# A graph layer on one core: the join between the stages with extra matmuls and another order, and the first stage's transfers in another order

## The chip, the cores and the metric

The kernel runs on one core of one Trainium2 chip, in one launch. The metric is the device time of one execution in microseconds; a kernel's time is the median of several runs. The engines are named as in the profile: PE is TensorE, PEld its weight loads, DVE VectorE, ACT ScalarE, POOL GpSimd, SP SyncE, which here only asks for transfers.

## The reference

The input is x, 6250 nodes by 256 channels in float32, and 106,250 edges (src, dst) sorted by dst.

```python
edge_index = jnp.stack([src, dst])
xn = _layernorm(x, axis=-1)
x = x + gnn(xn, edge_index, W, a_src, a_dst) + mix(xn[None], Wqkv, Wout, bout)[0]
x = x + ffn(_layernorm(x, axis=-1)[None], gate_w, gate_b, w1, b1, w2, b2, gamma, beta)[0]
```

`gnn` is graph attention with 8 heads of 32 channels: for each node a softmax over its incoming edges, and the weighted sum of the projected sources. `mix` is linear attention over all nodes: q, k, v of 8 heads of 64, k and v normalized, `out = q (k^T v) / n`, and an output projection with a bias. `ffn` is a mixture of experts: a gate picks 2 of 16 experts for each node, the two gate values go through a softmax, each expert is `relu(x w1 + b1) w2 + b2` with 512 hidden channels; then x + moe is normalized with gamma and beta.

## The kernel before, in words

The nodes lie in 49 tiles of 128 rows, the tiles in 7 groups of G = 7. There are five stages, each a block of code for every engine, and semaphores order the engines inside a block.

**Stage one** normalizes x and projects it. Tile by tile, ScalarE normalizes (`norm`), TensorE transposes (`turn`), ScalarE copies the transposed tile from PSUM into one of four buffers xnT (`move_in`), TensorE projects (`project`), and ScalarE and VectorE weight the result and split it into three bfloat16 parts of a table. SP's queue, in program order: seven loads of x (`x_in`, 0.9 MB each, the last in two pieces), two small loads of list ends behind the first, then for each tile a store of its transposed xnT (128 KB, `xnT_d`, semaphore `kept`), and among these the stores of the table, each for seven tiles. `move_in` of tile t waits for the store of tile t - 4, which used the same buffer. ScalarE's queue loads W, a_src and a_dst, then kv_raw (1 MB), wout_raw and wq (0.5 MB each); TensorE's `weights` step, six times from tile 8 on, transposes kv_raw and wout_raw. POOL makes eight shifted copies each of the dst and the src lists in DRAM (`dst_win`, `src_win`), and later gathers windows from them; the src copies come behind the tile counts.

**The edge stage** gathers table rows for the edges and sums them by one-hot matmuls, and computes the dense part of `mix` beside it.

**The join** adds x, the graph part and the `mix` part, normalizes the sum, computes the gate and sends every row to a slot of its two experts. All engines run the same loop over groups, in program order:

- VectorE, for group g: `sweep(g, g+1)` joins the seven tiles of the next group, four instructions a tile, the last of which adds TensorE's `mix` from PSUM and signals `x1_ready`. `spread_of(g+1)` takes the variance. `choose(g)` reads the gate logits of group g, finds the two best experts, signals `e_in` (ScalarE then takes the Exp of the gap) and `both_ready` (TensorE then counts ranks), waits for the sends of the group before (`sent`, since they read stage_x), reads the ranks, computes the slots and signals `meta_ready` to POOL; then waits for the Exp and computes the shares. `invert(g+1)` turns the root of ScalarE into the scale and signals `scaled`.
- ScalarE, for group g: waits for `scaled`, then `normed` for each tile writes row2 of the group, and between these it copies the transposed tiles (row2T, L1645). Then it takes the root for the next group (`root`), stages four tiles (`stage_`: three copies of row2, two into stage_x and one into work), takes the Exp, and stages three more. Root and Exp lie in different tables, which ScalarE loads anew each time.
- TensorE, for group g and tile i: `turn`, `mix` of tile i + 2 of the next group, `gates` of tile i - 1; at the end the first two `mix` of the group after next, and `rank`. `mix` of a tile waits for the join of the tile two before it, whose PSUM bank it takes.
- POOL: `send(g)` waits for `meta_ready`, then issues 14 indirect DMAs, two for each tile, each tile after it is staged.
- SP loads x and xnT again, tile by tile, then a broadcast of b2 (2 MB).

Behind the groups VectorE computes a plan of expert tiles, and TensorE runs WARM matmuls of 512 columns on b2 that nobody reads, while POOL's last sends land. **The expert stage** runs 114 tiles through their experts, and **the combine stage** adds each node's two results and normalizes.

Of the kernel before, what the change touches and what calls it, by code (L numbers as in the profile page):

```python
# [7 lines left out]
P = 128  # L8
# [38 lines left out]
G = 7  # L47
# [99 lines left out]
def build(nc, x, src, dst, gnn_W, a_src, a_dst, Wqkv, Wout, bout, gate_w, gate_b, w1, b1, w2, b2,  # L147
          gamma, beta, out):
    ctx = ExitStack()
    with ctx:  # L150
# [87 lines left out]
        with ab:  # L238
# [46 lines left out]
            wx_in, w_in = early_sem("wx_in"), early_sem("w_in")  # L285
# [20 lines left out]
            with nc.Block() as block:  # L306
                @block.sync
                def _(sp):
                    full, whole = (ETILES - 1) * P, (ETILES - 1) // P
                    for g in range(GROUPS):  # L310
                        tiles = G if g < GROUPS - 1 else G - 1
                        sp.dma_start(acc[:, g * G:g * G + tiles, 0:C],
                                     x[g * G * P:(g * G + tiles) * P, :].rearrange("(t p) c -> p t c", p=P)).then_inc(x_in[g], 16)
                        if g == 0:
                            sp.wait_ge(padded, 1)
                            last_of = dst[0:full].rearrange("(t e) -> t e", e=P)[:, P - 1:P]
                            left = ETILES - 1 - whole * P
                            with nc.allow_non_contiguous_dma(reason="830 numbers"):
                                sp.dma_start(ends[:, 0:whole].unsqueeze(2),
                                             last_of[0:whole * P, :].rearrange("(c p) e -> p c e", p=P)).then_inc(ends_in, 16)  # L320
                                sp.dma_start(ends[0:left, whole:whole + 1], last_of[whole * P:ETILES - 1, :]).then_inc(ends_in, 16)
                    sp.wait_ge(last_zero, 1)
                    sp.dma_start(acc[0:LAST, TILES - 1, 0:C], x[(TILES - 1) * P:N, :]).then_inc(x_in[GROUPS - 1], 16)
# [9 lines left out]
                    for t in range(TILES):  # L333
                        sp.wait_ge(xnT_ready, t + 1)
                        sp.dma_start(xnT_d[t, :, :], xnT[:, t % 4, :]).then_inc(kept[t % 4], 16)
                        if t == 2:
                            sp.wait_ge(wext_ready, 1)
                            sp.dma_start(wext_d.rearrange("c p e -> p c e"), wext[:, :, :]).then_inc(wext_kept, 16)
# [14 lines left out]
                    sp.wait_ge(wext_kept, 16)  # L353
                    sp.wait_ge(table_out, 16 * stores)
# [86 lines left out]
                def _(pe):  # L441
# [23 lines left out]
                    def weights(f):  # L465
                        if f == 0:
                            pe.wait_ge(w_in, 48)
# [36 lines left out]
                def _(act):  # L504
# [3 lines left out]
                    act.dma_start(kv_raw, Wqkv[INNER:3 * INNER, :].rearrange("(r p) c -> p r c", p=P)).then_inc(w_in, 16)  # L508
                    act.dma_start(wout_raw, Wout.rearrange("(r p) c -> p r c", p=P)).then_inc(w_in, 16)
                    act.dma_start(wq[:, :, :], Wqkv[0:INNER, :].rearrange("(r p) c -> p r c", p=P)).then_inc(w_in, 16)  # L510
# [774 lines left out]
        with ExitStack() as stage2:  # L1285
# [10 lines left out]
            with ExitStack() as stage:  # L1296
# [99 lines left out]
                WARM = 9  # L1396
# [5 lines left out]
                with nc.Block() as block:  # L1402
# [87 lines left out]
                    def _(pe):  # L1490
# [32 lines left out]

                        pe.wait_ge(preset, 1)
# [10 lines left out]
                        def group(g, left):  # L1535

                            for i in range(G):
                                turn(g, i)
                                if left > 0 and i + 2 < G:
                                    mix(g + 1, i + 2)  # L1540
                                if i > 0:
                                    gates(g, i - 1)
                            gates(g, G - 1)
                            if left > 1:
                                mix(g + 2, 0)
                                mix(g + 2, 1)
                            rank(g)
# [69 lines left out]
                    def _(act):  # L1617
# [19 lines left out]
                        def group(g, more):  # L1637
# [3 lines left out]
                            for i in range(G):  # L1641
                                if i + 2 < G:
                                    normed(g, i + 2)
                                act.wait_ge(row2_turned, g * G + i + 1)
                                act.copy(row2T[:, i % 2, :], bank[2 + i % 2][:, 0:C]).then_inc(row2T_ready, 1)  # L1645
                            if more:
                                root(g + 1)
                            stage_(g, range(G // 2 + 1))
                            act.wait_ge(e_in, g + 1)
                            act.activation(gap[:, :], gap[:, :], ACT.Exp).then_inc(e_out, 1)  # L1650
                            stage_(g, range(G // 2 + 1, G))

                        root(0)
                        group(0, True)
                        with act.Fori(1, GROUPS - 1) as g:
                            group(g, True)
                        group(GROUPS - 1, False)
# [74 lines left out]
                    def _(dve):  # L1732
# [68 lines left out]
                        def choose(g):  # L1801
# [28 lines left out]
                            if not starts(g):  # L1830
                                for i in range(G):
                                    dve.wait_ge(sent[i], 32 * g + COUNTED)
                            for q in range(2):
                                chosen.go(dve.tensor_copy(stage_x[:, :, q, C], dest[:, :, q]))
# [11 lines left out]
                            chosen.done(dve.tensor_copy(slot[:, :, :], slot_f[:, :, :]))  # L1846
                            chosen.done(dve.tensor_scalar(dest[:, :, :], dest[:, :, :], float(2 * P * G), None, ALU.add))
                            dve.sem_inc(meta_ready, 1)

# [6 lines left out]
                            assert chosen.n == CHOICE, chosen.n  # L1856
                            chosen.at(chosen.base + CHOICE)
# [6 lines left out]
                        def group(g):  # L1864
# [3 lines left out]
                            invert(g + 1)  # L1868
# [228 lines left out]
```

## Time and profile before

| | |
|---|---|
| median of three runs | 1760.04 us (1756.75 to 1765.0) |
| profiled execution | 1757.2 us, span 1755.5 us |
| TensorE's mean granted clock | 0.935 |
| busy: PE, PEld, DVE, ACT, POOL | 1502.1, 1213.3, 821.2, 593.8, 999.1 us |
| stage one | 0 to about 144.5 us |
| edge stage | to about 1015 us |
| join | to 1237.86 us, the experts' first turn |
| experts | to about 1630 us |
| combine | to 1755.5 us |

All times of the trace count from the start of the span. A group of instructions stands in one line with its start, its time, its engine and line, what it writes and reads, and in square brackets how long its engine stood before it and what released it; "issue" means that the profile shows no releaser. A clock of 1.00 is 2.4 GHz, 0.50 is 1.2 GHz; a value between is a mean over a stretch that holds both. A float32 matmul call appears as two instructions. The profiled execution is one run; its time differs from the median of the runs by 2.8 us.

### The profile page before, as it was taken

The numbers are of one execution on the slowest core, as the hardware profiler recorded it, in microseconds if no ns is written. First come the engines' busy times: TensorE is split into PE (matmuls) and PEld (weight loads), VectorE is DVE, ScalarE is ACT, GpSimd is POOL, SyncE is SP. The second block draws the span as 40 slices with busy tenths as digits, with TensorE's granted clock in tenths as the row PEclk, the third lists the DMA queues.
The fourth block names the chain that finished last, engine by engine and source line by source line (L and its number), as shares of the span: only waits on it lengthen the run. The fifth ranks groups of instructions, "written<-read, shape, count | busy, mean of one in ns | idle before, by whom it ended". The sixth has DMA issues, their size and how long they took to land. (4 is left out here: it accounts for less than half of the span.)

```text
span 1755.5 us, 34229 instructions
## 1 busy us (share of the span) xinstructions
PE 1502.1 (86%) x9935; PEld 1213.3 (69%) x9935; DVE 821.2 (47%) x2055; ACT 593.8 (34%) x1620; POOL 999.1 (57%) x1006
## 2 busy tenths in 40 slices
PE   2896988888886899999999977764799999999977
PEld 2664645455544788877787755552799999999966
DVE  5686543444435665655555257762122222222258
ACT  1683322222221333333333126653223332333243
POOL 4365777777777777777777705556233333333212
PEclk8798999999997999999999987776899999999988
DMA  9666666666665455454555544445757567858375
GB/s 317 221 207 195 177 175 177 174 171 179 170 176 155 127 136 134 133 136 133 140 138 136 151 140 136 150 153 132 246 178 246 169 222 254 271 166 274 113 258 181
DMA packets 180095, 313.67 MB, mean 179 GB/s; under 512 B 24342, under 2 KB 119961, under 8 KB 179632
## 3 DMA queue, kind: packets, MB, share of 16 engines
q0 software_dynamic: 51872, 162.28, 32.8%
q1 hardware_dynamic: 125776, 148.21, 26.5%
q10 hardware_dynamic: 2400, 2.62, 0.5%
q8 instruction: 21, 0.34, 0.1%
q14 instruction: 26, 0.21, 0.0%
HBM read 315.57 MB, written 60.78 MB: 214 GB/s over the span
## 5 line engine op out<-in xcount | busy, mean ns | idle before, releaser
L735 POOL DMA_INDIRECT got<-table,idx x627 | 671.3, 1071 | 210.5 <-issue 151.8
L841 PE MATMUL bank<-got,onehot 128*128 128x264 bf16 x1881 | 293.7, 279 | 67.0 <-DMA got<-table,idx 65.9
L890 PE MATMUL bank<-region,kvz 128*128 128x264 bf16 x2352 | 305.9, 275 | 0.0
L1708 POOL DMA_INDIRECT moe_d<-region,goal x114 | 111.8, 981 | 296.1 <-DVE region L1930 282.0
L841 PEld LDWEIGHTS bank<-got,onehot 128*128 128x128 bf16 x1881 | 173.1, 98 | 153.8 <-DMA got<-table,idx 98.1
L890 PEld LDWEIGHTS bank<-region,kvz 128*128 128x128 bf16 x2352 | 226.6, 98 | 28.4
L1668 ACT ACTIVATE region<-bank,b1T 128x128 f32<-128x128 f32 x456 | 130.4, 368 | 327.9 <-PE bank L1580 327.9
L768 ACT CAST kvz<-bank 128x392 bf16<-128x392 f32 x256 | 124.5, 486 | 286.1 <-PE bank L879 285.3
L1930 DVE TENSOR_TENSOR region<-bank,b_bc 128x256 f32<-128x256 f32 x114 | 48.4, 425 | 328.8 <-PE bank L1590 328.8
L850 PE MATMUL bank<-kvz,region 128*128 128x512 f32 x392 | 182.5, 610 | 6.6 <-DVEq L966 6.2
L1698 POOL DMA_INDIRECT slots_x<-region,slot x98 | 97.6, 996 | 109.5 <-ACT region L1631 66.4
L1022 DVE TENSOR_TENSOR region<-iota_h,low_cols 128x512 bf16<-128x512 bf16 x128 | 89.2, 697 | 144.1 <-PE bank L879 143.2
L999 DVE TENSOR_REDUCE kv_var<-kvz 128x16 f32<-128x1024 f32 x49 | 59.8, 1220 | 187.8 <-ACT kvz L758 187.8
L850 PEld LDWEIGHTS bank<-kvz,region 128*128 128x128 f32 x392 | 72.9, 196 | 84.9 <-issue 76.5
L1023 DVE TENSOR_TENSOR region<-iota_k,key_cols 128x784 bf16<-128x784 bf16 x128 | 124.0, 969 | 0.0
L1580 PEld LDWEIGHTS bank<-region 128*128 128x128 f32 x928 | 114.9, 195 | 3.4 <-DVE region L1922 0.6
L1580 PE MATMUL bank<-region 128*128 128x128 f32 x928 | 115.4, 278 | 0.1
L994 DVE TENSOR_TENSOR onehot<-iota_h,dst_cols 128x1280 bf16<-128x1280 bf16 x66 | 93.9, 1424 | 45.1 <-PE bank L841 45.1
L1580 PEld LDWEIGHTS bank<-region,kvz 128*128 128x128 f32 x896 | 108.8, 192 | 2.9
L1580 PE MATMUL bank<-region,kvz 128*128 128x128 f32 x896 | 109.1, 275 | 0.0
L1590 PE MATMUL bank<-region 128*128 128x256 f32 x456 | 107.9, 379 | 0.0
L1590 PE MATMUL bank<-kvz,region 128*128 128x256 f32 x456 | 107.9, 379 | 0.0
(288 smaller groups left out, 2086.5 us busy)
## 6 DMA issues: line engine op xcount, KB each, us to landing
region<-in_L_ffn_w SPq DMA_DIRECT2D x115, 512.0 KB
kvz<-in_L_ffn_w SPq DMA_DIRECT2D x113, 512.0 KB
region<-slots_x SPq DMA_DIRECT2D x114, 128.5 KB, 3.5
region<-xnT_d SPq DMA_DIRECT2D x98, 128.0 KB, 2.4
region<-moe_d SPq DMA_DIRECT2D x24, 512.0 KB, 5.0
got<-table,idx POOLq DMA_INDIRECT x627, 3.3
table<-region SPq DMA_DIRECT2D x6, 1386.0 KB, 5.5
xnT_d<-xnT SPq DMA_DIRECT2D x49, 128.0 KB
```

The source lines that it names most:

```text
L735: pool.indirect_dma_start(got[:, i, :, :].rearrange("p q c -> p (q c)"), None, table, bass.IndirectOffsetOnAxis(ap=idx[:, u, i:i + 1], axis=0)
L768: act.copy(pair_counts[u][:, :, 2 * QUAD * s:2 * QUAD * (s + 1)], bank[2 + s % 2][:, 0:2 * KEYS].rearrange("p (t n) -> p t n", t=TILES)).t ...
L841: m = pe.matmul(bank[u][:, 0:ROW], onehot[:, i, :], got[:, i, q, :], start=i == 0 and q == 0, stop=i == SLICES - 1 and q == PARTS - 1)
L850: m = pe.matmul(to[:, :], kv_x[:, b, c * P:(c + 1) * P], wkvT[:, c, o:o + INNER], start=c == 0, stop=c == 1)
L890: m = pe.matmul(bank[4 + u][:, 0:ROW], pair_counts[u][:, t, :], parts[:, t, q, :], start=t == 0 and q == 0, stop=t == TILES - 1 and q == P ...
L994: dve.tensor_tensor(onehot[:, a:z, :], over(iota_h[:, :], z - a), spread(dst_cols[:, bass.ds(j * SLICES + a, z - a)], P), ALU.is_equal).th ...
L1023: dve.tensor_tensor(key_hot[:, m % 2, :, :], over(iota_k[:, :], 4), spread(key_cols[:, at], KEYS), ALU.is_equal).then_inc(hot_ready, 1)
L1580: m = pe.matmul(bank[2 + b][:, f * P:(f + 1) * P], w1_s[i][:, c, f * P:(f + 1) * P], inT[:, b, c * P:(c + 1) * P], start=c == 0, stop=c == 1)
L1590: m = pe.matmul(bank[4 + b][:, 0:C], hid[:, b, f, :], w2_s[i][:, f, :], start=f == 0, stop=f == FC - 1)
L1668: a = act.activation(hid[:, b, f, :], bank[2 + b][:, f * P:(f + 1) * P], ACT.Relu, bias=b1T[:, bass.ds(e * FC + f, 1)])
L1698: pool.indirect_dma_start(slots_x, bass.IndirectOffsetOnAxis(ap=slot[:, q, i:i + 1], axis=0), stage_x[:, i, q, :], None, bounds_check=SLOT ...
L1708: pool.indirect_dma_start(moe_d, bass.IndirectOffsetOnAxis(ap=goal[:, m, :], axis=0), res[:, m % 4, :], None, bounds_check=2 * TILES * P - ...
```

## The change

In stage one SP loads three groups of x, then kv_raw and wout_raw, which leave ScalarE's queue; the other four groups of x follow the xnT stores of tiles 1, 8, 15 and 22, and wq that of tile 12. TensorE's `weights` waits for two transfers instead of three, and SP waits for wq at the end of the stage.

In the join, TensorE runs ten matmuls of 256 columns (`keep_going`), whose result nobody reads, between the turn of a group's first tile and the next `mix`, in all groups but the last. ScalarE stages three tiles before the root and two between root and Exp; the last two it stages in the next group, between that group's `normed` steps. VectorE runs `invert(g+1)` inside `choose(g)`, behind `both_ready` and ahead of the ranks; it waits for the Exp and computes the shares before the slots are copied; the wait for `sent` moves behind this, ahead of the slot copy, and `meta_ready` is signalled after the slot copy and the two copies of dest into stage_x. WARM is 22 instead of 9.

```diff
@@ stage one, SP
+                    def load_x(g):
                         tiles = G if g < GROUPS - 1 else G - 1
                         sp.dma_start(acc[:, g * G:g * G + tiles, 0:C], ...).then_inc(x_in[g], 16)
+                        if g == GROUPS - 1:
+                            sp.wait_ge(last_zero, 1)
+                            sp.dma_start(acc[0:LAST, TILES - 1, 0:C], x[(TILES - 1) * P:N, :]).then_inc(x_in[g], 16)
+                    SOON = 3
-                    for g in range(GROUPS):
+                    for g in range(SOON):
+                        load_x(g)
...
-                    sp.wait_ge(last_zero, 1)
-                    sp.dma_start(acc[0:LAST, TILES - 1, 0:C], x[(TILES - 1) * P:N, :]).then_inc(x_in[GROUPS - 1], 16)
+                    sp.dma_start(kv_raw, Wqkv[INNER:3 * INNER, :].rearrange("(r p) c -> p r c", p=P)).then_inc(w_in, 16)
+                    sp.dma_start(wout_raw, Wout.rearrange("(r p) c -> p r c", p=P)).then_inc(w_in, 16)
...
                         sp.dma_start(xnT_d[t, :, :], xnT[:, t % 4, :]).then_inc(kept[t % 4], 16)
+                        if t % G == 1 and t // G + SOON < GROUPS:
+                            load_x(t // G + SOON)
+                        if t == 12:
+                            sp.dma_start(wq[:, :, :], Wqkv[0:INNER, :].rearrange("(r p) c -> p r c", p=P)).then_inc(wq_in, 16)
...
+                    sp.wait_ge(wq_in, 16)
@@ stage one, TensorE and ScalarE
-                            pe.wait_ge(w_in, 48)
+                            pe.wait_ge(w_in, 32)
-                    act.dma_start(kv_raw, ...).then_inc(w_in, 16)
-                    act.dma_start(wout_raw, ...).then_inc(w_in, 16)
-                    act.dma_start(wq[:, :, :], ...).then_inc(w_in, 16)
@@ join, TensorE
-                WARM = 9
+                WARM = 22
+                        def keep_going(n):
+                            for _ in range(n):
+                                pe.matmul(bank[5][:, 0:C], ident[:, :], gamma_bc[:, :], start=True, stop=True)
...
                                 turn(g, i)
+                                if i == 0 and left > 0:
+                                    keep_going(10)
                                 if left > 0 and i + 2 < G:
                                     mix(g + 1, i + 2)
@@ join, ScalarE
-                        def group(g, more):
+                        SOON, LATER = G // 2, G - 2
+                        def group(g, first, more):
                             act.wait_ge(scaled, g + 1)
                             normed(g, 0)
                             normed(g, 1)
                             for i in range(G):
+                                if not first and LATER + i < G:
+                                    stage_(g - 1, (LATER + i,))
                                 if i + 2 < G:
                                     normed(g, i + 2)
...
+                            stage_(g, range(SOON))
                             if more:
                                 root(g + 1)
-                            stage_(g, range(G // 2 + 1))
+                            stage_(g, range(SOON, LATER))
                             act.wait_ge(e_in, g + 1)
                             act.activation(gap[:, :], gap[:, :], ACT.Exp).then_inc(e_out, 1)
-                            stage_(g, range(G // 2 + 1, G))
...
+                        stage_(GROUPS - 1, range(LATER, G))
@@ join, VectorE, choose(g)
                             dve.sem_inc(both_ready, 1)
-                            if not starts(g):
-                                for i in range(G):
-                                    dve.wait_ge(sent[i], 32 * g + COUNTED)
-                            for q in range(2):
-                                chosen.go(dve.tensor_copy(stage_x[:, :, q, C], dest[:, :, q]))
+                            if not last_group:
+                                invert(g + 1)
                             dve.wait_ge(ranked, g + 1)
...
-                            chosen.done(dve.tensor_copy(slot[:, :, :], slot_f[:, :, :]))
-                            chosen.done(dve.tensor_scalar(dest[:, :, :], dest[:, :, :], float(2 * P * G), None, ALU.add))
-                            dve.sem_inc(meta_ready, 1)
                             dve.wait_ge(e_out, g + 1)
...
+                            if not starts(g):
+                                for i in range(G):
+                                    dve.wait_ge(sent[i], 32 * g + COUNTED)
+                            chosen.go(dve.tensor_copy(slot[:, :, :], slot_f[:, :, :]))
+                            for q in range(2):
+                                chosen.go(dve.tensor_copy(stage_x[:, :, q, C], dest[:, :, q]))
+                            dve.wait_ge(ch_dve, chosen.base + chosen.n)
+                            dve.sem_inc(meta_ready, 1)
+                            chosen.done(dve.tensor_scalar(dest[:, :, :], dest[:, :, :], float(2 * P * G), None, ALU.add))
...
                             choose(g)
-                            invert(g + 1)
```

## Rows read from the trace of the kernel before

**Rows 1.** By stage: stretch, length, busy of PE...POOL, clock, DMA share, GB/s.

```profile
0.00:144.50 144.50, 93.50 (x444) 71.74 (x444) 100.62 (x312) 82.37 (x256) 64.61 (x82) 0.86 0.73 250
...
1015.00:1237.86 222.86, 134.31 (x677) 108.33 (x675) 133.65 (x600) 107.72 (x275) 99.47 (x108) 0.75 0.51 148
```

**Rows 2.** Order of time, a middle join group: start, us, instruction [idle before <-releaser].

```profile
1101.80 0.37 ACT L1645 COPY kvz<-bank 128x256 f32<-128x256 f32 x1 [0.24 <-PE bank L1511]
...
1102.19 1.28 ACT L1623 ACT_TABLE_LOAD   x1
...
1103.60 0.70 ACT L1630 COPY region<-kvz 128x256 f32<-128x256 f32 x2
...
1106.20 0.28 DVE L1828 TENSOR_TENSOR both<-one 128x112 bf16<-128x112 f32 x1
...
1111.53 1.58 ACT L1634 ACTIVATE kvz<-acc,off,rs 128x256 f32 x3
...
1112.26 0.68 PE L1511 MATMUL bank<-ident,kvz 128*128 128x128 f32 x2 [5.22 <-ACT kvz L1634]
...
1112.67 0.42 DVE L1764 TENSOR_TENSOR acc<-kvz,bank 128x256 f32 x1
...
1113.15 1.22 PE L1501 MATMUL bank<-bout_bc,ident 128*128 128x256 f32 x2 [0.21 <-DVE acc L1764]
...
1125.69 0.37 ACT L1645 COPY kvz<-bank 128x256 f32<-128x256 f32 x1 [0.25 <-PE bank L1511]
```

**Rows 3.** Two half-microsecond stretches of the same group, columns as above.

```profile
1107.50:1108.00 0.50, 0.00 (x0) 0.00 (x0) 0.43 (x3) 0.50 (x1) 0.00 (x0) 0.92 0.00 0
...
1118.00:1118.50 0.50, 0.50 (x3) 0.46 (x2) 0.00 (x0) 0.00 (x0) 0.25 (x1) 0.84 0.84 184
```

**Rows 4.** Order of time, the join's first group.

```profile
1043.62 0.70 PE L1501 MATMUL bank<-bout_bc,ident 128*128 128x256 f32 x2 [0.36 <-DVE acc L1764]
...
1053.84 0.37 ACT L1645 COPY kvz<-bank 128x256 f32<-128x256 f32 x1 [0.25 <-PE bank L1511]
```

**Rows 5.** Order of time, stage one: SP's loads, tile pipeline, POOL's copies.

```profile
2.62 24.26 SPq L312 DMA_DIRECT2D acc<-in_x  x6
...
44.42 0.37 ACT L525 COPY xnT<-bank 128x256 f32<-128x256 f32 x1 [7.02 <-issue]
...
44.84 1.25 PE L461 MATMUL bank<-wext,xnT 128*128 128x264 f32 x2 [5.73 <-ACT xnT L525]
...
56.17 3.94 POOL L405 DMA_DIRECT2D src_win<-src_rows  x8
...
68.89 0.37 ACT L525 COPY xnT<-bank 128x256 f32<-128x256 f32 x1 [2.62 <-DMA xnT_d<-xnT]
```

**Rows 6.** Busy time in two stretches of stage one.

```profile
35.00:40.00 5.00, 4.11 (x12) 2.88 (x12) 2.20 (x12) 1.29 (x4) 1.33 (x1) 0.50 1.05 352
...
40.00:45.00 5.00, 0.16 (x1) 0.16 (x1) 0.10 (x1) 0.58 (x3) 0.18 (x1) 0.50 0.57 199
```

**Rows 7.** Order of time, and stretches, from the warm-up to the experts.

```profile
1214.28 9.37 PE L1604 MATMUL bank<-b_bc,ident 128*128 128x512 f32 x18
...
1217.00:1217.50 0.50, 0.50 (x3) 0.26 (x2) 0.00 (x0) 0.00 (x0) 0.50 (x1) 0.85 1.06 224
...
1227.00:1227.50 0.50, 0.00 (x0) 0.00 (x0) 0.00 (x0) 0.00 (x0) 0.50 (x1) 0.89 0.80 123
...
1237.86 1.12 PE L1571 MATMUL bank<-ident,region 128*128 128x128 f32 x4 [14.21 <-DMA region<-slots_x]
```

**Rows 8.** Order of time, the join's last groups: waits for sends, POOL's sends.

```profile
1159.42 0.25 DVE L1834 COPY region<-dest 128x7 f32<-128x7 f32 x2 [5.18 <-DMA slots_x<-region,slot]
...
1177.92 1.28 ACT L1623 ACT_TABLE_LOAD   x1
...
1205.63 0.25 DVE L1834 COPY region<-dest 128x7 f32<-128x7 f32 x2 [4.65 <-DMA slots_x<-region,slot]
...
1209.17 0.97 POOL L1698 DMA_INDIRECT slots_x<-region,slot  x1 [5.37 <-DVEq L1848]
```

More of the change, by code:

```diff
@@ L284, in build @@
             x_in = [early_sem(f"x_in{g}") for g in range(GROUPS)]
-            wx_in, w_in = early_sem("wx_in"), early_sem("w_in")
+            wx_in, w_in, wq_in = early_sem("wx_in"), early_sem("w_in"), early_sem("wq_in")
             copied, tail_in, tail_out = early_sem("copied"), early_sem("tail_in"), early_sem("tail_out")
@@ L507, in _ @@
                         act.dma_start(a_bc[:, q, :], a.rearrange("h d -> (h d)").partition_broadcast(P)).then_inc(wx_in, 16)
-                    act.dma_start(kv_raw, Wqkv[INNER:3 * INNER, :].rearrange("(r p) c -> p r c", p=P)).then_inc(w_in, 16)
-                    act.dma_start(wout_raw, Wout.rearrange("(r p) c -> p r c", p=P)).then_inc(w_in, 16)
-                    act.dma_start(wq[:, :, :], Wqkv[0:INNER, :].rearrange("(r p) c -> p r c", p=P)).then_inc(w_in, 16)
                     act.preload_act_table(ACT.Exp)
@@ L1645, in group @@
                                 act.copy(row2T[:, i % 2, :], bank[2 + i % 2][:, 0:C]).then_inc(row2T_ready, 1)
+                            stage_(g, range(SOON))
                             if more:
                                 root(g + 1)
-                            stage_(g, range(G // 2 + 1))
+                            stage_(g, range(SOON, LATER))
                             act.wait_ge(e_in, g + 1)
                             act.activation(gap[:, :], gap[:, :], ACT.Exp).then_inc(e_out, 1)
-                            stage_(g, range(G // 2 + 1, G))
                         root(0)
-                        group(0, True)
+                        group(0, True, True)
                         with act.Fori(1, GROUPS - 1) as g:
-                            group(g, True)
-                        group(GROUPS - 1, False)
+                            group(g, False, True)
+                        group(GROUPS - 1, False, False)
+                        stage_(GROUPS - 1, range(LATER, G))
                         e_reg = act.alloc_register("expert_act")
@@ L1855, in choose @@
                                 chosen.go(dve.tensor_copy(share_f[:, bass.ds(g * G + q * TILES, G)], duo[:, q, :]))
-                            assert chosen.n == CHOICE, chosen.n
-                            chosen.at(chosen.base + CHOICE)
+                            if not starts(g):
[7 more added lines that the diff above has]
+                            chosen.done(dve.tensor_scalar(dest[:, :, :], dest[:, :, :], float(2 * P * G), None, ALU.add))
+                            assert chosen.n == CHOICE + (0 if last_group else INVERT), chosen.n
+                            chosen.at(chosen.base + chosen.n)
                         share_f = share[:, :, :].rearrange("p q t -> p (q t)")
```

## The prediction

> **What bounds the kernel now.** I read the table by stages first, then the order of time inside the two stages that the change touches, then the granted clock in half-microsecond stretches. The change touches stage one (0 to 144.5 us) and the join (1015 to 1237.9 us) [rows 1]; the edge stage between them and the expert and combine stages behind them keep their instructions, except for more warm-up matmuls ahead of the experts. In the join TensorE is busy 134 of 223 us at a mean clock of 0.75, and the DMA share is 0.51: no engine is full, so a chain that goes round once for each group of seven tiles sets the time.
>
> That chain, in a middle group [rows 2]: call E the end of a group's last row2T copy, E2 = 1101.80 + 0.37 = 1102.17. ScalarE then loads the Sqrt table and takes the root, stages seven tiles and takes one Exp with its table in between; the next group's `normed` starts at 1111.53, E + 9.36. TensorE turns that tile at 1112.26. VectorE, having worked through `choose`, ends the first join of the next group at 1112.67 + 0.42 = 1113.09, and this releases the third `mix` at 1113.15, E + 10.98. From there to E3 (1125.69 + 0.37 = 1126.06) it takes 12.91 us; the period is 23.89 us. The clock fell near 1107.9 and came back near 1118.2 [rows 3], so 5.0 us of the 12.91 ran at the lower level (1.2 instead of 2.4 GHz). Group 0, where TensorE stood only 0.36 us, shows the same stretch at full clock: 1043.62 to E0 = 1053.84 + 0.37 = 1054.21, 10.6 us [rows 4].
>
> In stage one the tile pipeline waits. ScalarE stands for 7.02 us until 44.42 [rows 5]: the fifth xnT copy overwrites the buffer of the first xnT store, and SP reached that store only when its loads of x were all issued, at 2.62 + 24.26 = 26.9 us. From 40 to 45 us next to nothing computes, the clock is at 0.50 and the DMA share falls to 0.57 [rows 6]. A second such wait, 2.62 us until 68.89, follows the eight src_win copies that POOL issues from 56.17 on.
>
> **Stage one, step by step.** SP now asks for x groups 0 to 2, then kv_raw and wout_raw, and only then stores; x groups 3 to 6 follow the stores of tiles 1, 8, 15 and 22, and wq that of tile 12. Ahead of the first store lie 3 x 0.9 + 1.5 = 4.2 MB instead of 6.4, and the 2 MB on ScalarE's queue that ran beside them are gone; the three issues there came ahead of ScalarE's first work and held up nothing. Some 4 MB leave the crowded beginning, 12 us at the 352 GB/s of 35 to 40 us [rows 6]. So the first store lands well before 37.4, when ScalarE begins to wait, and the 7.02 us go. Next late is TensorE, which without the wait is busy to 39.1 (44.84 less its own idle 5.73): the product that starts at 44.84 comes 5.7 us earlier. It takes 1.25 us there at half clock, and the clock should return sooner if the work isn't broken in two; I add 1 us for it, bounds 0 and 2.
>
> Against this stands the second wait. The src_win copies start after a count that comes some 6 us earlier too, and now 0.9 MB of x, 2.6 us at that rate, stand on SP's queue just ahead of the stores that they hold up. The 2.62 us can vanish, if the stores get ahead of the copies, or double. I take half a microsecond more: 5.7 + 1 - 0.5 = 6.2 us gained; bounds 9.3 and 3.1. The pace afterwards, POOL's gathers and the table stores stay, and each x load is asked for eleven tiles ahead of its statistics. By the Trainium skill (DMA: Bandwidth & Descriptors, Queues, rings and completion order) one ring's descriptors start in order and each DMA engine takes turns between the rings, which speaks against loads inside the store stream; by it the doubled wait would stand and the stage gain 4.1 us. The wait of a small store behind big copies at 68.89 agrees.
>
> **The join, step by step.** ScalarE now stages three tiles, takes the root, stages two, takes the Exp, and leaves two stagings to the next group. One staging is (1111.53 - 1103.60 - 1.28 - 0.21)/7 = 0.92 us [rows 2]. From E: 2.76, then 1.28 + 0.21 for the root, 1.84, and 1.49 for the Exp: `normed` at E + 7.6 instead of 9.36, and the turn at E + 8.2. `invert` runs right behind `both` (1106.20 + 0.28, E + 4.3), when the root (E + 4.25) is just there; it fits into VectorE's wait for the rank and costs nothing.
>
> VectorE is not faster by it. The wait for the Exp, met at E + 7.6, now stands ahead of the slots, and behind it stand the slot copy, POOL's signal and the next sweep. After it come duo and share, 1.2 us, slot and stage_x, 0.5, and dest, 0.2 (eight small instructions with their gaps): the sweep begins at E + 9.6, the first join ends at E + 11.05, as now. POOL's signal comes at E + 9.3, some 2 us later than now; the wait for the earlier sends is met by then in the middle groups.
>
> Between the turn and the third `mix` TensorE now runs ten matmuls of 256 columns, which `mix` can't pass in its queue. Their price: the 9 warm-up calls are 18 instructions of 512 columns in 9.37 us from 1214.28 on, the clock low until 1217.13 [rows 7]; with c for one at full clock, 2.85/(2c) + 6.52/c = 18, so c = 0.44 us. A call of ten is two instructions of half that width: 0.43 us at full, 0.86 at half clock, and ten cost 4.3 to 8.6 us. The hole from the rank to the turn shrinks from 5.22 us to 3.4; the clock fell within 1 us of the rank (1112.26 - 5.22 = 1107.04), so it falls still. It returned after 2.9 us of work in the warm-up and after 5.9 in the middle group (1112.26 to 1118.2). The turn takes 0.68 at half clock, the fill starts at E + 8.9, the clock is back at E + 11.1 to 14.1, and the fill ends at E + 14.3 to 15.8 (8.9 + 8.6, less half of what is left at the return). With 10.6 us from there the period is 24.9 to 26.4, middle 25.7. What was open for a fill is 8.9 to 11.05, 2.1 us. With the clock up throughout, the fill ends at E + 12.9 and the period is 23.5.
>
> Group by group: group 0 loses the whole fill at full clock, less its 0.36 us of idle [rows 4]: +3.9. E0 to E2 took 47.96; after, 24.4 (no Sqrt table to load in group 1, so all comes 1.3 us earlier) and 25.7: +2.1. E2 to E3 +1.8. E3 to E5 took 51.8 (1177.9 less 1126.06), as VectorE stood 5.18 us until 1159.42 for sends that the load of b2 held up [rows 8]; that wait now stands behind the scale, and its end at about E + 9.5 is covered by the fill: 51.4, -0.4. In the last group POOL starts 3.5 us after the earlier sends land (1205.63 to 1209.17 [rows 8]), as rank and slots lie between; now 1.9 us less, but those sends start 2 us later, with a slower tail of stagings: +0.4. Sum +7.8, with the two ends of the clock's return +3.9 and +11.3.
>
> **The warm-up** grows from 9 to 22 calls: 26 instructions of 0.44, 11.4 us. It ended 14.2 us ahead of the first turn at 1237.86 [rows 7], so now 2.8 us ahead; the rows hide it, and if they came 3 us sooner it would begin to cost. The clock fell 3.7 us after the last of them (1223.65 to 1227.4). If it survives, the experts' beginning at half speed gains some 3 us. I take -0.5, bounds -3 and +1.
>
> Sum: 7.8 - 6.2 - 0.5 = +1.1 us. On the profiled execution's 1757.2 us (span 1755.5) this is 1758.3; the median of the three runs is 1760.04, 2.8 us above it, so I forecast 1761 us. A measurement of this kernel can tell about 0.5%, 8.8 us, from no change; this is within it.
>
> **Rivals.** First, the fill pays: the clock holds over the hole. Then E0 to E1 takes 22.3 (all 1.3 earlier) and the others 23.5: 3.9 - 2.2 - 0.4 - 4.8 + 0.4 = -3 for the join; with -7.5 for stage one and -1 for the warm-up, 1748.5. For it speaks group 0 at full clock without long holes; against it, that the fill stands behind the hole and not in it. The Trainium skill (TensorE: Matmul & The Clock Gate, Loop structure matters more than you think) has matmuls that follow each other closely keep the clock; that is this rival's rule.
>
> Second, slower: the x loads hold up the xnT stores, and ScalarE stalls behind each. Four stalls of 2.6 us less the 6.7 gained before, +3.7, with the join's +7.8 and -0.5: 1771. For it speaks the 2.62 us wait; against it the stage's mean DMA share, 0.73 [rows 1]. It decides from the point where a store lands later than four tiles after it was asked for.
>
> Third, the clock returns only when the fill is over: it ends at E + 17.5, the period is 28.1 (26.8 from E0 to E1), the join 3.9 + 6.9 + 4.2 + 4.4 + 0.4 = +20 and the kernel 1773. Against it stands the warm-up's return after 2.9 us.
>
> **Chances.** The forecast 0.61, its own range 1752 to 1769; the fill pays 0.20; loads hold the stores 0.10; slow clock 0.09. The range of 1750 to 1770 reaches into both sides and leaves out about half of the rivals. From the same cases: faster by over 0.5% 0.20, within 0.62, slower 0.18.
>
> **What would show it.** In the profile after: no wait for an xnT store near 40 us, tile 4's copy at 37 to 38 us, the edge stage some 6 us earlier. In the join, the third `mix` 14 to 16 us after E with VectorE waiting for it; periods near 25.7; E0 about 4 us later; a wait of VectorE for the sends near b2 that nothing waits for. I am wrong if the middle groups go round in under 23.9 us, or if stage one ends less than 3 or more than 9.3 us earlier.

## The result, and the profile after

The changed kernel takes 1755.19 us (median of 19 runs, 1749.56 to 1763.01) against 1760.04: a ratio of 0.9971, interval 0.9959 to 0.9982, or 5.1 us less. I had forecast 1761, a loss of 1.1 us. The gain is under the 0.5% that I called no change, but its interval (3.2 to 7.2) excludes zero, and its sign is the other one. The profiled execution has a span of 1749.7 us against 1755.5.

First the two stages. The rows give length, busy time of TensorE, its weight loads, VectorE, ScalarE and POOL, then clock, DMA share and GB/s; the boundaries are the first product of the edge stage and the first expert tile, as in [rows 1]. The two stretches of five microseconds answer to [rows 6].

```profile
0.00:134.41 134.41, 89.13 (x444) 66.51 (x444) 100.61 (x312) 81.92 (x256) 64.81 (x82) 0.93 0.79 268
35.00:40.00 5.00, 5.00 (x26) 4.35 (x25) 4.13 (x18) 3.70 (x13) 1.51 (x1) 0.71 0.77 269
40.00:45.00 5.00, 4.95 (x31) 3.89 (x31) 4.02 (x14) 4.01 (x15) 2.88 (x3) 1.00 0.45 133
1000.75:1231.67 230.92, 169.82 (x824) 136.46 (x821) 134.15 (x600) 107.55 (x275) 99.80 (x108) 0.84 0.51 143
```

Stage one is 10.1 us shorter, and its stretch at 40 us, empty before, is full of work at the upper clock. The last row also holds the 11 us before the join's first mix; from that mix (before: 1026.06, after: 1011.80) to the first expert tile (1237.86, 1231.67) it is 211.8 us before and 219.9 after. The pair of profiles adds up like this, in us, to the first gather, to the first mix, to the first expert tile, and to the end:

| | stage one | edge | join | experts, combine | span |
|---|---|---|---|---|---|
| before | 145.8 | 880.2 | 211.8 | 517.6 | 1755.5 |
| after | 135.9 | 875.9 | 219.9 | 518.0 | 1749.7 |
| difference | -9.9 | -4.3 | +8.1 | +0.4 | -5.8 |

The edge stage is the same code. Over the sixteen profiles of this case, with either stage one in front, it took 875.3 to 884.3 us; its 4.3 us belong to the execution and not to the change. A single pair of spans can't tell 5 us; the terms inside the two stages can, and so can the timed ratios over many runs.

ScalarE's xnT copies in stage one, in order of time, answer to [rows 5]: start, us, instruction, and in brackets how long the engine stood and for what. The four rows are tile 4 and tiles 14 to 16.

```profile
36.42 0.36 ACT L534 COPY xnT<-bank 128x256 f32<-128x256 f32 x1
...
59.75 0.37 ACT L534 COPY xnT<-bank 128x256 f32<-128x256 f32 x1 [1.97 <-issue]
63.62 0.37 ACT L534 COPY xnT<-bank 128x256 f32<-128x256 f32 x1 [1.81 <-issue]
67.52 0.37 ACT L534 COPY xnT<-bank 128x256 f32<-128x256 f32 x1 [2.35 <-issue]
```

Tile 4 no longer waits (8.0 us earlier than 44.42). The second wait has become three, 6.1 us in all, on tiles 14 to 16.

A middle group of the join answers to [rows 2]; E is 1094.88 + 0.37 = 1095.25.

```profile
1094.88 0.37 ACT L1665 COPY kvz<-bank 128x256 f32<-128x256 f32 x1 [0.25 <-PE bank L1520]
...
1103.49 0.69 PE L1520 MATMUL bank<-ident,kvz 128*128 128x128 f32 x2 [3.25 <-ACT kvz L1650]
...
1103.97 5.62 PE L1536 MATMUL bank<-gamma_bc,ident 128*128 128x256 f32 x20
...
1106.69 0.42 DVE L1785 TENSOR_TENSOR acc<-kvz,bank 128x256 f32 x1
...
1109.43 0.59 PE L1510 MATMUL bank<-bout_bc,ident 128*128 128x256 f32 x2
...
1119.41 0.37 ACT L1665 COPY kvz<-bank 128x256 f32<-128x256 f32 x1 [0.24 <-PE bank L1520]
```

And the clock there, in half-microsecond stretches as in [rows 3]:

```profile
1102.50:1103.00 0.50, 0.00 (x0) 0.00 (x0) 0.02 (x1) 0.49 (x3) 0.00 (x0) 0.86 0.00 0
...
1106.00:1106.50 0.50, 0.50 (x3) 0.38 (x3) 0.36 (x2) 0.50 (x3) 0.50 (x1) 0.73 0.00 0
```

The turn comes at E + 8.2, the fill takes TensorE to E + 14.2, VectorE had released the third mix at 1107.11, E + 11.9. The clock falls near 1102.9 in the hole ahead of the fill and is back at 1106.2, E + 11. The group goes round in 24.53 us, 0.6 more than before.

### The profile page after: what moved, and what is told of

It reads as the page before. It is cut to its first block and busy times, and to the rows that moved or that the text cites. A ratio compares the mean times of both kernels' runs of the same rounds, so it can differ in the third digit from the quotient of the medians.

```text
span 1749.7 us, 34534 instructions
## 1 busy us (share of the span) xinstructions
PE 1530.3 (87%) x10081; PEld 1234.9 (71%) x10081; DVE 821.5 (47%) x2055; ACT 592.5 (34%) x1620; POOL 998.5 (57%) x1006
```

## The experiments

Times are medians; ratios are against the kernel before on the same chip, so they can be compared with 0.9971. The same ratio can come out some 0.2% apart from one series of runs to the next: the kernel with wq late, whose stages take about what the changed kernel's take, gave 0.9991. Where 2 us matter I go by the stage's rows.

**The two halves alone.** The first kernel takes the hunks of stage one, the second those of the join and the warm-up.

> The kernel before with stage one's new order of transfers alone; the join as before. Theory A (stage one was mis-sized): the whole stage gains what the profile after shows, the first gather of the edge stage at 137 instead of 147.2 us, and all of it reaches the end: 1750 (ratio 0.9943). Theory B (stage one gave the forecast 6 us, and the rest of what the edge stage was earlier is run-to-run difference of the edge stage, or of the profile): first gather near 141, 1754 (0.9965).

> The kernel before with the join's part alone (fill, order of slots and scale, 22 warm-up calls); stage one as before. Theory A (the join costs what was forecast, 8 us between the first mix and the first expert tile, 1 back in the experts' beginning): 1766 to 1768 (ratio 1.004). Theory B (the join's price in the profile after belongs to that execution, the fill pays nearly for itself): 1760 to 1762 (1.001).

Stage one alone: 1751.38 us, 0.9954 (0.9938 to 0.9969), a gain of 8.1 us (5.5 to 10.9); the first gather is at 136.93. The join alone: 1765.0, 1.0025 (1.0009 to 1.0041), a loss of 4.4 (1.6 to 7.2). The ratio of the first lies halfway between its theories (0.9943 and 0.9965), and its interval holds both, so the rows decide. The theories' gathers (147.2, 137 and 141) go by the second gather of each kernel, 147.21 before and 137.27 after; here the second is at 138.32, nearer to theory A. The second ratio lies between its theories too. The sum of the two, -3.7, agrees with the whole.

**No fill.**

```diff
-                                if i == 0 and left > 0:
-                                    keep_going(10)
```

> The changed kernel without the ten fill matmuls in each group. Theory A (the fill only blocks the third mix; the clock would come back at E + 11 without it too): third mix at E + 11.9, period 22.3, group 0 4.7 us shorter: 16 us less than the changed kernel, 1739. Theory B (the fill brings the clock back and pays with that for its own time): without it the clock stays low to about E + 16, the period stays at 24.5 to 25, only group 0's 4.7 us are gained: 1750.5. Theory C (the fill pays more than it costs): period over 25.5, 1757 or more.

1748.88 us, 0.9941 (0.9925 to 0.9956): some 5 us faster than the change. Group 0, from its first mix to E0, is 29.56 instead of 33.87; the middle groups (here and below the two periods from E1 to E3) 24.0 instead of 24.5 to 24.9. This is theory B in its mechanism: without the fill the third mix is free at E + 11.9, but it starts at the lower clock, as the rows of busy time show, and the clock is back at E + 15.2. The period is 0.5 to 1 us shorter than B had it, so the fill did not quite pay for itself in the middle groups either.

```profile
1099.00:1102.50 3.50, 0.46 (x3) 0.06 (x2) 2.20 (x10) 3.25 (x10) 1.23 (x2) 0.50 0.00 0
1102.50:1105.50 3.00, 3.00 (x8) 2.36 (x9) 2.55 (x7) 0.00 (x0) 2.39 (x3) 0.50 0.65 200
1106.00:1109.00 3.00, 3.00 (x20) 2.72 (x18) 2.60 (x7) 1.62 (x4) 2.09 (x4) 1.00 0.84 254
```

From the mix at 1102.49 TensorE does 3 us of work at 0.50, where it loses about 1.5. The ten calls bought that back and blocked the mix for 2.3 us.

**Warm-up of 9.**

```diff
-                WARM = 22
+                WARM = 9
```

> The changed kernel with 9 warm-up calls as before. Theory A (the longer warm-up saves 1.1 us at half clock in the first expert tiles and hides behind the last sends): 1 us more than the changed kernel, 1756.3. Theory B (the join's end is 1.5 us longer because of the warm-up's 20 us): 1754.5 or less.

1755.63 us, 0.9983 (0.9968 to 0.9997): it overlaps with 0.9971. From the first expert turn to the second full `down` it takes 10.69 us with 9 calls here, 10.54 with 22 in the changed kernel, 11.64 in the kernel before. Over all profiles it is 10.3 to 11.6 with 9 calls (mean of five 11.0) and 10.1 to 11.6 with 22 (mean of eleven 10.6). So what the longer warm-up is worth stays open: 0.4 us on the means, within what executions differ by. It costs nothing that shows.

**A shorter fill, and a fill in the hole.**

```diff
-                                if i == 0 and left > 0:
-                                    keep_going(10)
+                                if i == 0:
+                                    keep_going(fill)     # 0 in the first group, then 4 (in the hole: 6)
...
                             rank(g)
+                            if left > 0:
+                                keep_going(7)            # in the hole only
```

> The changed kernel with four fill matmul calls behind the first turn instead of ten, and none in the first group. Theory A (what brings the clock back is TensorE's unbroken work from the turn on; ten calls are simply too long, as the third mix is free at E + 11.9 without them): clock up at E + 11 as with ten, third mix at E + 12.2, period 22.6 (no fill 23.9, ten 24.5 to 24.9), group 0 as without fill: 1742 (0.990). Theory B (the clock needs the ten calls): it comes back near E + 15 as without fill, period 24: 1749 as without fill.

> The changed kernel with the fill put where TensorE stands: seven calls behind each rank, six behind the first turn, none in the first group. Theory A (the clock fell because TensorE stood between the rank and the turn): the clock stays at its upper level through the group, the third mix starts at E + 11.9, period 22.3: 1740 (0.9885). Theory B (the clock falls there whatever runs): period 24 or more, 1749 or more.

Four calls: 1745.03 us, 0.9926 (0.9901 to 0.9952), middle groups 22.4 to 22.7. In the hole: 1738.4, 0.9895 (0.9872 to 0.9919), 22.4. Theory A in both; with four calls the clock came back at E + 12.5, later than with ten but well ahead of the E + 15.2 without fill. Both reach about the same middle period. Rows of the fill in the hole, one group, TensorE in order of time and then the busy time of the whole group:

```profile
1091.46 3.27 PE L1536 MATMUL bank<-gamma_bc,ident 128*128 128x256 f32 x14
1094.70 0.44 PE L1520 MATMUL bank<-ident,kvz 128*128 128x128 f32 x2
1094.97 2.75 PE L1536 MATMUL bank<-gamma_bc,ident 128*128 128x256 f32 x12
1098.37 0.70 PE L1510 MATMUL bank<-bout_bc,ident 128*128 128x256 f32 x2 [0.65 <-DVE acc L1788]
```

```profile
1086.46:1108.90 22.44, 20.45 (x119) 17.42 (x118) 18.27 (x84) 15.36 (x41) 14.05 (x15) 1.00 0.53 164
```

The clock is 1.00 through the whole group, and TensorE waits for VectorE at the third mix (0.65) instead of the other way round. The Trainium skill (TensorE: Matmul & The Clock Gate, Loop structure matters more than you think) has matmuls that follow each other closely keep the clock; this trace agrees, and the changed kernel's, 0.50 behind a hole of 3.25 us, does too.

**What holds up the stores of stage one.** Three kernels move one suspect each: the load of wq, the x load behind tile 8, POOL's src_win copies.

```diff
-                        if t == 12:
+                        if t == 34:
                             sp.dma_start(wq[:, :, :], ...
```

```diff
-                    SOON = 3
+                    SOON = 4
...
-                        if t % G == 1 and t // G + SOON < GROUPS:
-                            load_x(t // G + SOON)
+                        if t in (1, 15, 22):
+                            load_x({1: 4, 15: 5, 22: 6}[t])
```

```diff
                     shift_lists(dst_win, dst_rows)
+                    shift_lists(src_win, src_rows)
...
-                    shift_lists(src_win, src_rows)
```

> The changed kernel with the load of wq asked for behind the store of tile 34 instead of tile 12. Theory A (the stalls of tiles 14 to 16 in stage one, 1.97, 1.81 and 2.35 us, come from the stores that stand behind this load on SP's queue, which takes 6.96 us to ask for it): they go, the clock does not fall at 62, and stage one ends 4 to 6 us earlier: 1750. Theory B (they come from POOL's eight copies and the x load before them): stalls stay, 1755.

> The changed kernel with four groups of x asked for first instead of three, and the others behind the stores of tiles 1, 15 and 22: none behind tile 8, shortly ahead of POOL's eight copies. Theory A (the x load behind tile 8 holds up the stores that tiles 14 to 16 wait for): those three stalls, 6.1 us in all, shrink to 2.6 or less, stage one ends 3 to 4 us earlier: 1752. Theory B (POOL's eight copies alone hold the stores up, as they did before): stalls and end as in the changed kernel, 1755. The first store can land later in both, without a wait.

> The changed kernel with POOL's eight src_win copies asked for right behind the eight dst_win copies (near 30 us) instead of behind the head_rows gathers (47.87 us). Theory A (these copies are what the stores of tiles 10 to 12 wait behind, so they make the three stalls of tiles 14 to 16 and the fall of the clock at 62): the stalls go, the clock stays up from 38 to 85, and stage one ends 6 to 9 us earlier: 1748. The earlier stores may wait instead, behind sixteen copies, near tile 4: then 1755 and a new stall at 37 to 42. Theory B (the copies are not the cause): stalls as in the changed kernel.

wq late: 1754.43 us, 0.9991; the stalls are 1.30, 1.05 and 3.22 us, 5.6 in all, and the last tile's copy is at 123.43 (changed kernel: 123.55). x load away: 1750.42, 0.996 (0.9945 to 0.9976); two stalls of 3.36 and 2.12, 5.5 in all, last copy at 123.24. Neither load is the cause of these stalls; theory B both times, as far as these go. The copies early: 1759.05, 1.0012 (0.9997 to 1.0027), and these are its xnT copies of tiles 7 and 8, and of tiles 14 to 15:

```profile
48.72 0.37 ACT L534 COPY xnT<-bank 128x256 f32<-128x256 f32 x1 [3.94 <-issue]
53.51 0.37 ACT L534 COPY xnT<-bank 128x256 f32<-128x256 f32 x1 [3.22 <-PE bank L465]
...
67.64 0.36 ACT L534 COPY xnT<-bank 128x256 f32<-128x256 f32 x1
69.69 0.37 ACT L534 COPY xnT<-bank 128x256 f32<-128x256 f32 x1
```

The stalls have gone with the copies: those at tiles 14 to 16 are away, and 7.2 us of new ones stand behind the place where the copies now are, at 45 to 53 us and not at 37 to 42. Tiles 12 to 16 take 9.0 us instead of 16.1, tiles 4 to 8 14.8 instead of 8.2. The last tile's copy is 7.7 us later; 2.2 of that lie ahead of the first copy, in this execution's start, and 4.3 in tiles 17 to 20, to which I come back below. So POOL's copies hold the stores up, and they stood in the kernel before, too.

**TensorE kept busy in the kernel before.** No transfer is moved; matmuls without a use stand ahead of tile 4's product.

```diff
+                        if s == 5:
+                            for _ in range(17):          # 11 in the first of the two
+                                pe.matmul(bank[5][:, 0:C], ident[:, :], wext[:, 0, 0:C], start=True, stop=True)
                         if s > 0:
                             project(s - 1)
```

> The kernel before with eleven matmul calls of 256 columns on TensorE ahead of tile 4's product in stage one, where it stood 5.73 us; no transfer is moved. Theory A (half of what the stage gained beyond the forecast is the clock: the wait broke TensorE's work, and the product began again at the lower level): the clock rises near 39, tile 4's copy stays at 44 us, and tile 8's copy comes at 52.6 instead of 55.2. Theory B (tiles 5 to 8 were slow because of the transfers): tile 8 stays at 55.2.

> As the run before with TensorE kept busy ahead of tile 4's product, with seventeen calls instead of eleven, which ended 2 us ahead of the product, after which the clock fell again at 47. Now TensorE works on until the product, some 45 us. Theory A (the lower clock behind the wait is what tiles 5 to 8 cost): the clock stays up from 38 on, and from tile 4's copy to tile 8's it takes 8.2 us, as in the changed kernel, instead of 10.8. Theory B (the transfers made these tiles slow): 10 to 10.8.

With eleven calls the work ends at 42.7, the clock falls again at 46.9, and tile 8's copy is at 55.08: the gap was only shortened, and this decides nothing. With seventeen, rows in order of time (the fill, then the copies of tiles 4, 5 and 8):

```profile
37.93 7.50 PE L486 MATMUL bank<-wext,ident 128*128 128x256 f32 x34
```

```profile
45.77 0.37 ACT L528 COPY xnT<-bank 128x256 f32<-128x256 f32 x1 [8.95 <-issue]
47.23 0.36 ACT L528 COPY xnT<-bank 128x256 f32<-128x256 f32 x1
...
52.89 0.35 ACT L528 COPY xnT<-bank 128x256 f32<-128x256 f32 x1
```

Busy time from 45 to 50 us, first with the fill, then in the kernel before, there with a later stretch that is used below:

```profile
45.00:50.00 5.00, 4.22 (x27) 3.21 (x25) 3.10 (x11) 3.24 (x11) 0.17 (x1) 1.00 0.19 65
```

```profile
45.00:50.00 5.00, 5.00 (x19) 4.57 (x20) 3.09 (x11) 2.75 (x9) 0.06 (x1) 0.50 0.18 62
80.00:85.00 5.00, 4.14 (x14) 3.55 (x15) 4.79 (x22) 3.03 (x9) 1.03 (x1) 0.55 0.34 125
```

ScalarE's wait is even longer, 8.95 us, but tiles 4 to 8 take 7.1 us instead of 10.8: theory A. They take 10.1 to 11.5 us in all three profiles where the clock is low there (the kernel before, the join alone, the eleven calls). The last tile's copy comes at 128.54 instead of 134.68, but only part of these 6.1 us is this clock's: 0.6 lie ahead of tile 3, ScalarE's longer wait takes 1.9 back, tiles 4 to 8 give 3.7, tiles 12 to 16 take 0.5 back, and tiles 17 to 20 give 4.2, for another reason (below).

**A version that beats both.** To the fill in the hole two edits are added: b2's load (a copy to all partitions) behind the first group's loads of the join, with a semaphore of its own; then the Exp right behind the root. The last kernel also takes the src_win copies early.

```diff
                         load(0)
+                        sp.dma_start(b2_bc[:, :], ...).then_inc(b2_in, 16)
...
-                        sp.dma_start(b2_bc[:, :], ...).then_inc(js_in, 16)
```

```diff
-                            stage_(g, range(SOON, LATER))
                             act.wait_ge(e_in, g + 1)
                             act.activation(gap[:, :], gap[:, :], ACT.Exp).then_inc(e_out, 1)
+                            stage_(g, range(SOON, LATER))
```

> The kernel with the fill in the hole (7 calls behind each rank, 6 behind the first turn, none in the first group), and the load of b2 asked for behind the first group's loads of the join instead of behind the last group's. Theory A (the 5.3 us by which the fifth period, 27.7, is longer than the others, 22.4, are sends that this load holds up): the fifth period falls to 22.5 and the kernel to 1733 (0.987). Theory B (something else holds the sends there, or the load disturbs the first group as much): 1738 as before.

> As the run before, and ScalarE takes the Exp right behind the root, ahead of the fourth and fifth staging. Theory A (VectorE's wait for the Exp, 0.8 us in a middle group, delays the next sweep and so the third mix): the sweep begins 0.8 us earlier, period 21.7, 4 us less than the run before: 1729. Theory B (the third mix is not set by it): the same as the run before.

> All that paid, together: fill in the hole, b2 early, Exp behind the root, src_win copies early. If the copies are the cause (theory A of the run before): 1731.8 less 7, 1725 (0.982). If they are not, or only shift the stall: 1732.

b2 early: 1735.95 us, 0.9881 (0.9859 to 0.9904); the fifth period falls from 27.73 to 23.57, the middle ones stay at 22.4. With the Exp: 1731.84, 0.9861 (0.984 to 0.9882), which overlaps with the run before; but the middle periods are 21.8, and VectorE's wait for the Exp, 0.6 to 0.7 us in these groups, is gone; E0 to E6 takes 124.6 us against 142.3 in the changed kernel. With the copies early it is 1735.64, 0.9885 (0.986 to 0.991), no faster: they only shift the stall, as the run on them alone had shown. The best of all is 1731.84 us, 1.4% under the kernel before.

## Why the prediction was wrong

Two terms failed, both of them the clock's: "I add 1 us" in stage one, and the time of the clock's return in the join. Both made the forecast too slow. Stage one also gained from an overlap that stood in no term. Together this turned the sign. Over several profiles the first gather is at 145.8 and 147.4 us with the old stage one (two profiles) and at 134.9 to 139.5, mean 136.9, with the changed one (eight): 9.6 less, where I forecast 6.2. From the join's first mix to the first expert tile it takes 210.2 to 213.2, mean 212.0, with the old join (four) and 216.9 to 219.9, mean 218.0, with the changed one (five): 6.0 more, where I forecast 7.8. By the timed halves the misses are 1.9 us in stage one and 2.9 in join and warm-up, so which of the two is the larger isn't settled.

**Stage one.** I forecast 6.2 us, bounds 3.1 and 9.3; it is 8.1 by the timed ratio of stage one alone, whose interval (5.5 to 10.9) holds 6.2, and 9.9 (first gather) to 11.1 (last tile) in the rows of the pair. Its terms, from the copies of the 49 tiles (after less before, counted along the pipeline):

- The start is 0.9 us earlier in this execution (0.2 in the run of stage one alone). No term.
- "TensorE next, 5.7 us earlier": tile 5's copy is 6.8 earlier, 6.0 without the start. Right.
- "I add 1 us" for the clock, bounds 0 and 2: tiles 5 to 8 gained another 3.8 us. This is the term that was mis-sized. I had priced one product at half clock. But behind the wait the clock stays at 0.50 until about 53 us, eight microseconds of dense work; in the changed kernel, where TensorE works on, it is up at 37.9. It had fallen earlier, at 29.3, in a stop of 6.28 us that both kernels have (5.07 after; row below), so the wait kept it down. The run with seventeen calls shows that it is the clock and not the transfers: it gives 3.7 us in these tiles with the wait left in.
- "Half a microsecond more" for the second wait, with a doubling as the bound: tiles 12 to 16 lost 2.4. Inside the bounds, by the forecast's own mechanism: POOL's copies. The x load behind tile 8, which I had named beside them, is not the cause.
- Not in the sum: tiles 17 to 20 gained 4.4. Before, VectorE's computation of the windows stops TensorE behind tile 17, and the clock falls to 0.55 for 80 to 85 us (row above). After, that computation (65.5 to 69.4) lies beside the third of the new stalls, and the clock is at 1.00 from 70 to 75. So the stall and the computation now cost one wait instead of two. Two runs bear this out, though neither was made for it. With seventeen calls in the kernel before, a stall of 2.76 us at tile 16 falls beside the computation, and tiles 17 to 20 take 7.2 us (kernel before 11.4, changed kernel 7.0); with the src_win copies early no stall is beside it, and they take 11.3. Over the sixteen profiles they take 6.7 to 7.7 us in the ten with a stall at tile 16, and 9.3 to 11.4 in the six without.
- Tiles 26 to 30 lost 1.6 to one more late store (a stop of 0.77 us at tile 27) and to TensorE behind it. Not in the sum either. The store that tile 27 waits for, tile 23's, stands right behind the last loads of x on SP's queue; no run moves these, so whether they hold it up is not shown.

The stop in the kernel before in which the clock fell:

```profile
33.55 1.22 PE L461 MATMUL bank<-wext,xnT 128*128 128x264 f32 x2 [6.28 <-DVE y L593]
```

The first and the last row of that computation in the changed kernel, and the clock beside and behind it:

```profile
65.46 1.05 DVE L634 TENSOR_SCALAR region<-head_rows,node_col 128x128 f32<-128x128 int32 x5
...
69.24 0.15 DVE L648 TENSOR_TENSOR win_q<-row_f,shift_f 128x4 int32<-128x4 f32 x1
```

```profile
62.00:68.00 6.00, 4.42 (x15) 3.11 (x15) 3.74 (x13) 2.04 (x8) 0.00 (x0) 0.50 1.07 361
...
70.00:75.00 5.00, 4.83 (x27) 3.60 (x26) 4.93 (x21) 4.26 (x13) 1.57 (x2) 1.00 0.61 220
```

0.9 + 6.0 + 3.8 - 2.4 + 4.4 - 1.6 = 11.1. I followed one wait to its successor and stopped there; what the wait did to the clock of the work behind it was as large as half the wait. My upper bound was also added up wrongly: with the clock's term at its own bound of 2 and the second wait gone it is 5.7 + 2 + 2.6 = 10.3, and not 9.3.

The stall and the computation side by side in the kernel before with seventeen calls, first the start of VectorE's computation, then tile 16's copy:

```profile
71.46 1.05 DVE L628 TENSOR_SCALAR region<-head_rows,node_col 128x128 f32<-128x128 int32 x5
...
73.93 0.37 ACT L528 COPY xnT<-bank 128x256 f32<-128x256 f32 x1 [2.76 <-issue]
```

**The join** was right in its mechanism and its sign, and too large: 7.8 less 0.5 forecast, just above the interval of the join alone, 4.4 (1.6 to 7.2). Turn at E + 8.2, as forecast; third mix at E + 14.2 (forecast 14.3 to 15.8); 10.35 us from there (10.6); group 0 longer by 4.3 for its fill (3.9), shown by taking the fill out. The mis-sized term is the clock's return: I had it at E + 11.1 to 14.1 and took the middle; it came at E + 11. So the middle periods are 24.5 to 24.9, not 25.7, and E0 to E3 takes 74.1 us instead of 75.8. From E3 to E5 it takes 50.8 (51.4 forecast): the waits for the sends near b2 are covered, as I said. What I called eight small instructions of VectorE took 0.8 us longer (sweep at E + 10.4, not 9.6), which the fill hid; that this miss cost nothing was luck. With the fill in the hole this chain is the bound, as the run with the Exp ahead shows.

Of the +8.1 in the pair of profiles some 1.4 us of group 0 (28.8 to 29.6 in nine other profiles without a fill there, where the kernel before's has 28.15) and 1.6 us between E6 and the first expert tile (41.1 to 43.9 over the profiles, whatever the kernel) are the execution's.

**The rivals.** The fill did not hold the clock: it stands behind the hole, and the clock falls in the hole. There is no stall behind each x load, and the one x load that was moved is not the cause of the stalls of tiles 14 to 16; only tile 27's short stop is left open. The clock does not wait for the end of the fill. I had written that I would be wrong if stage one ended over 9.3 us earlier, and in the rows that is what happened.

**The rule on rings** (the Trainium skill, DMA: Bandwidth & Descriptors, Queues, rings and completion order) would have had the stage gain 4.1 us. It gains twice that; the larger second wait that it spoke for is there, but it follows POOL's copies and not the loads on the stores' own queue.

## What to carry to other kernels

When a wait goes, price the clock of the work behind it too: look in the rows at how long TensorE ran at the lower clock after the wait, and count that work at half its time. Fill that is to hold the clock belongs in the hole itself and must end before the engine is wanted. Behind the hole a short fill can bring the clock back sooner (four calls: 24.0 down to 22.4 to 22.7 us), but what runs on after the next matmul is free only blocks it (ten calls: 24.5 to 24.9), and in a group without a hole it is all loss (4.3 us). A gain of 0.3% is read from the stages that were touched, since untouched ones move by more than that from one execution to the next.

## What the runs showed of the hardware

A wait of 5.7 us of TensorE was followed by eight microseconds at the lower clock; with matmuls in that wait the clock, up from 37.5 us on, stayed up (1.00 from 45 to 50), and the next four tiles took 7.1 us instead of 10.8 though ScalarE still waited. Eight copies from memory to memory, put on POOL's queue in 4 us, held up stores of 128 KB on SP's queue so that ScalarE stood 6.1 us in the changed kernel (2.6 in the kernel before), and the stall goes where the copies go. A load of b2 to all partitions held up the sends of another queue for some 4 us (period 27.73 to 23.57 when it was moved).
